# Two early units of the first expert between the attention stage and the routing plan, the first context in two transfers, and row numbers copied ahead of their wait

## The chip, the cores and the metric

The kernel runs on one core of one Trainium2 chip. The metric is the device time of one execution in microseconds (us). The engines are called PE (TensorE), DVE (VectorE), ACT (ScalarE), POOL (GpSimd) and SP (SyncE, which here only issues transfers and waits). The kernel before took 509.52 us, the median of three runs (506.81 to 514.49).

## What is computed

A gated cross-attention block is followed by a gated mixture of experts. There are 32 sequences of 112 tokens with 256 features (3584 tokens), and each sequence has a context of 375 rows. The reference, cut to what matters:

```python
x = x + tanh(g_xattn) * attention(layernorm(x), ctx)          # sigmoid scores, no softmax
h = layernorm(x)                                              # 3584 rows of 256
probs = softmax(h @ Wr); w, e = top_k(probs, 2)               # 8 experts
pos = rank of each assignment within its expert, in token order
keep = pos < 1024                                             # capacity
buf[e, pos] = h                                               # rows of each expert
out_e = (gelu(rms(buf) @ Wg[e]) * (rms(buf) @ Wu[e])) @ Wd[e] + buf
combined = h + sum over the 2 experts of w * out_e
overflow = any assignment of the token not kept -> row goes through a small dense FFN instead
x = x + tanh(g_ffn) * where(overflow, dense_ffn(h), combined)
```

## The kernel before

**Stage one, attention.** One loop over b = 0..31 handles one sequence (a "tile") per turn. SP loads x_sb (eight buffers, 112 KB each) and cx_sb (four buffers, 872 KB each: the context, its transpose and the transpose of x). DVE takes mean and variance (stats1, two tiles at a time), POOL computes the inverse root (power1), ACT writes the normalised row y_sb, and PE transposes it (turn_y), makes keys, queries, scores, values and output. PE's program order is turn_y(0), keys(0), queries(0), turn_y(1), then the loop. A second normalisation (stats2, args2, power2 on POOL, scales2, normal2 on ACT) gives the row in hrow. The weights of the value projection (wvn_sb, wv_sb, bv_sb) are loaded by ACT's own queue at the start and are wanted in turn b = 0 (semaphore const_in).

**Routing.** Tiles are routed in five groups, (0..5), (6..11), (12..17), (18..23), (24..31), numbered 0 to 4. Each group passes five parts on DVE: A (logits, the two best experts), N (counts), B (positions against the capacity), C (slot_i: each row's address in the DRAM table payload) and D (weights, and a_sc for the residual row base). PE adds ranks between N and B (ranks1) and between B and C (ranks2). Once C and D are done, POOL scatters every tile of the group with two indirect DMAs (scatter_rows, L440), and ACT makes `base` (make_base, L579), which SP stores to out (L308); base has two buffers, so a make_base waits for the store of two tiles before. Groups 0 to 2 are scattered inside the loop. Part D of group 3 runs in turn b = 31. LATE is 18: tiles 18..31 are scattered behind the loop, as are their bases.

**The plan.** After group 4, DVE turns the totals per expert (tot_ps) into numbers of units of 256 rows and their cumulated sums (L924 to L938), and signals plan_ok. PE, ACT, DVE, POOL and SP read loop bounds from it. SP then fills the unused end of an expert's last unit with pad rows (fill, L338, 544 KB, DRAM to DRAM), waits for all scatters (sc_out) and loads hg, one unit of 272 KB (load_unit, L357), always for the next unit.

**Stage two, experts.** For each unit PE transposes hg (next_hT, L1156), ACT and DVE split it into two parts (hgT, L649 and L944), PE makes gate and up (48 matmuls, L1037), ACT does gelu and DVE the product and the split (act), and PE makes down in four pieces (24 matmuls). In unit u, PE's order is gate_up(0), down(3) of the unit before, gate_up(1..3), next_hT of the next unit, down(0..2). In the first unit of each expert ACT and DVE also split the weights of the next expert (split_hi, split_lo). DVE weighs the unit before (yo, L956) once POOL has freed yo (yo_free); POOL's scatter (L471 to L482) waits for yo, copies the 256 row numbers from ring to sidx_now (L474) and adds yo to out with two indirect DMAs (L480). Then come extras (the last 16 columns of hg go to ring, L468, which frees hg) and landed (the adds have arrived). Behind experts 1, 3 and 5 stand the units of the dense FFN (fallback).

POOL's program at the seam between the stages is scatter_rows(18), power2(30), scatter_rows(19..31), wait for all base stores, extras(0), extras(1), wait for plan_ok. Its two issues of one tile take about 2.5 us.

## Time and profile before

| | before |
|---|---|
| median of three runs | 509.52 us |
| profiled execution, device time | 511.0 us |
| its span | 509.3 us |
| PE / PEld busy | 424.3 / 392.5 us (83% / 77%) |
| DVE / ACT / POOL busy | 292.9 / 242.0 / 224.9 us |
| chain that ended last, by engine | PE 53%, DVE 16%, DMA 15%, ACT 4%, POOL 3% |
| DMA | 79.62 MB, mean 156 GB/s |
| clock granted to PE, slices 16 to 19 of 40 (191 to 242 us) | 0.5 of full speed |

The page of the profile gives busy shares over the whole span, and the span cut into 40 slices of 12.7 us. The timeline gives single instructions in order, with the idle time ahead of them and what ended it in square brackets. The chain is the path of work and waits that ended last, followed backwards. In names, PEq, SPq or DVEq is the sequencer of that engine. A row of the timeline with "x2" merges two instructions of one line.

### The profile page before, as it was taken

What the parts mean: (1) busy time and instruction counts of PE and PEld (TensorE: products, weight loads), DVE (VectorE), ACT (ScalarE), POOL (GpSimd) and SP (SyncE); (2) the same over time, 40 slices, a digit from 0 to 9 for tenths busy, and PEclk for the clock granted to TensorE, in tenths of its full rate; (3) what the DMA queues carried; (4) which work ended last, traced back from release to release, by engine and by line L of the source; (5) the groups of instructions that cost most, each with busy time, mean ns of one, the idle gap of its engine ahead of it and who ended that gap; (6) DMA issues with size and microseconds to landing.
All of it is one profiled execution on the core that took longest, in us unless ns stands there. A gap on an engine that the chain in (4) does not pass through costs nothing.

```text
span 509.3 us, 10629 instructions
## 1 busy us (share of the span) xinstructions
PE 424.3 (83%) x3364; PEld 392.5 (77%) x3364; DVE 292.9 (58%) x926; ACT 242.0 (48%) x567; POOL 224.9 (44%) x294
## 2 busy tenths in 40 slices
PE   3999999998999990100999789999989999999990
PEld 2888878877888870100999789999979999899990
DVE  2245677686777774700647456576566484584550
ACT  3546665665666654020536344464444463363440
POOL 3033334475665756473035244443444252544442
PEclk9999999999999995555899899999999999999997
DMA  8478564697788663272375625655638335345241
GB/s 296 146 264 280 170 226 163 202 326 283 252 246 268 219 209 122 70 220 94 111 210 108 190 44 86 210 83 129 144 70 221 75 55 117 55 76 85 44 64 21
DMA packets 40411, 79.62 MB, mean 156 GB/s; under 512 B 5920, under 2 KB 26016, under 8 KB 40224
## 3 DMA queue, kind: packets, MB, share of 16 engines
q1 hardware_dynamic: 28112, 62.82, 38.1%
q0 software_dynamic: 11424, 15.41, 17.2%
q10 hardware_dynamic: 832, 0.86, 0.6%
q8 instruction: 21, 0.34, 0.3%
q14 instruction: 22, 0.18, 0.1%
HBM read 59.74 MB, written 24.63 MB: 166 GB/s over the span
## 4 chain that ended last, share of the span: by engine, by line
PE 53%; DVE 16%; DMA 15%; issue 6%; ACT 4%; POOL 3%; POOLq 1%; SPq 1%; DVEq 1%; ACTq 0%
PE bank L1037 50%; DMA out<-base 5%; DMA out<-yo,sidx_now 4%; DMA hg<-payload 3%; PE bank L1156 2%; ACT base L579 1%; DMA cx_sb<-cx 1%; DVE avT L741 1%; POOL out L480 1%; POOL payload L440 1%; DVE yo L956 1%; ACT hrow L567 1%; DMA out<-yo_fb,sidx_fb 1%; DVE bank L975 1%; DVE x L721 1%
## 5 line engine op out<-in xcount | busy, mean ns | idle before, releaser
L1037 PE MATMUL bank<-hgT,wg_sb 128*128 128x256 f32 x624 | 91.4, 283 | 5.1 <-DVE hgT L944 4.9
L480 POOL DMA_INDIRECT out<-yo,sidx_now x52 | 81.5, 1568 | 22.3 <-POOL sidx_now L474 14.4
L1037 PE MATMUL bank<-hgT,wu_sb 128*128 128x256 f32 x624 | 90.2, 281 | 0.0
L1037 PEld LDWEIGHTS bank<-hgT,wg_sb 128*128 128x128 f32 x624 | 81.2, 190 | 6.7 <-DVE hgT L944 4.8
L1037 PE MATMUL bank<-wd_sb,act 128*128 128x256 f32 x624 | 85.4, 285 | 0.7 <-DVE act L979 0.5
L1037 PEld LDWEIGHTS bank<-hgT,wu_sb 128*128 128x128 f32 x624 | 80.6, 190 | 0.0
L1037 PEld LDWEIGHTS bank<-wd_sb,act 128*128 128x128 f32 x624 | 77.7, 190 | 1.5 <-DVE act L979 1.3
L440 POOL DMA_INDIRECT payload<-hrow,slot_i x64 | 61.1, 954 | 38.2 <-issue 21.7
L660 ACT ACTIVATE gel<-bank 128x256 f32<-128x256 f32 x104 | 40.0, 384 | 79.7 <-PE bank L1037 75.6
L975 DVE TENSOR_TENSOR bank<-gel,bank 128x256 f32<-128x256 f32 x104 | 44.3, 426 | 48.6 <-ACT gel L660 44.9
L656 ACT ACTIVATE act<-bank 128x256 fp32r<-128x256 f32 x104 | 39.8, 383 | 37.0 <-DVE bank L975 36.0
L474 POOL COPY sidx_now<-ring 128x2 int32 x26 | 4.8, 185 | 117.7 <-DVE yo L956 114.8
L979 DVE TENSOR_TENSOR act<-bank,act 128x256 fp32r<-128x256 f32 x104 | 43.5, 419 | 17.1 <-ACT act L656 17.1
L1037 PE MATMUL bank<-z_sb,cx_sb 125*128 125x112 f32 x384 | 49.4, 280 | 0.0
L1156 PE MATMUL bank<-ident,hg 128*128 128x128 f32 x120 | 18.8, 280 | 34.7 <-DMA hg<-payload 34.5
L1037 PEld LDWEIGHTS bank<-z_sb,cx_sb 125*128 125x128 f32 x384 | 46.8, 196 | 0.1
L1037 PEld LDWEIGHTS bank<-wv_split,avT 128*112 128x112 f32 x192 | 24.1, 175 | 23.9 <-issue 12.7
L1156 PEld LDWEIGHTS bank<-ident,hg 128*128 128x128 f32 x120 | 13.9, 143 | 35.7 <-issue 30.7
L944 DVE TENSOR_TENSOR hgT<-bank,hgT 128x512 fp32r<-128x512 f32 x30 | 20.7, 690 | 33.6 <-ACT hgT L649 33.6
L1037 PE MATMUL bank<-wv_split,avT 128*112 128x264 f32 x192 | 31.6, 300 | 5.1 <-DVE avT L741 4.8
L956 DVE TENSOR_SCALAR yo<-bank,ring 128x256 f32<-128x256 f32 x52 | 22.8, 479 | 17.2 <-POOLq L488 11.5
L1037 PE MATMUL bank<-cx_sb,small_sb 128*64 128x375 f32 x128 | 29.1, 534 | 1.5 <-DMA cx_sb<-cx 1.5
(173 smaller groups left out, 681.9 us busy)
## 6 DMA issues: line engine op xcount, KB each, us to landing
cx_sb<-cx SPq DMA_DIRECT2D x32, 872.0 KB, 5.1
hg<-payload SPq DMA_DIRECT2D x30, 272.0 KB, 3.1
payload<-pad SPq DMA_DIRECT2D x8, 544.0 KB, 4.6
x_sb<-x SPq DMA_DIRECT2D x32, 112.0 KB, 5.0
out<-base SPq DMA_DIRECT2D x32, 112.0 KB, 3.5
raw_g<-wg SPq DMA_DIRECT2D x5, 512.0 KB, 5.7
raw_u<-wu SPq DMA_DIRECT2D x5, 512.0 KB, 6.5
raw_d<-wd SPq DMA_DIRECT2D x5, 512.0 KB, 7.2
```

The costliest lines, as they stand in the source:

```text
L440: gp.indirect_dma_start(out=payload, out_offset=bass.IndirectOffsetOnAxis(ap=slot_i[:, b, i:i + 1], axis=0), in_=hrow[:, b % HR, :], in_of ...
L480: gp.indirect_dma_start(out=out, out_offset=bass.IndirectOffsetOnAxis(ap=idx[:, i:i + 1], axis=0), in_=src[:, i, :], in_offset=None, compu ...
L567: sc.activation(hrow[:, t % HR, 0:HX], x1[:, t % 4, :], ACT.Identity, scale=rs2[:, t, 0:1], bias=nb2[:, t:t + 1]).then_inc(s["h_ok"], 1)
L579: sc.activation(base[:, t % 2, :], hrow[:, t % HR, 0:H], ACT.Identity, scale=a_sc[:, t:t + 1], bias=mv2[:, t, 0:1]).then_inc(s["base_ok"], 1)
L656: sc.activation(act[:, 0, f, :], bank[1 + f][:, UNIT:2 * UNIT], ACT.Copy).then_inc(hi_ok[f], 1)
L660: sc.activation(gel[:, f, :], bank[1 + f][:, 0:UNIT], ACT.Gelu).then_inc(gel_ok[f], 1)
L944: v.tensor_tensor(hgT[:, 1, :], bank[0][:], hgT[:, 0, :].bitcast(F32), ALU.subtract).then_inc(s["gT_ok"], 1)
L956: v.tensor_scalar(yo[:, i, :], bank[5 + i][:, 0:H], ring[:, bass.ds(slot, 1), i, e:e + 1].rearrange("p o w -> p (o w)"), None, ALU.mult).t ...
L975: v.tensor_tensor(bank[1 + f][:, UNIT:2 * UNIT], gel[:, f, :], bank[1 + f][:, UNIT:2 * UNIT], ALU.mult).then_inc(prod_ok[f], 1)
L979: v.tensor_tensor(act[:, 1, f, :], bank[1 + f][:, UNIT:2 * UNIT], act[:, 0, f, :].bitcast(F32), ALU.subtract).then_inc(act_ok[f], 1)
L1037: return t_e.matmul(o, l, r, start=first, stop=last)
L1156: last = t_e.transpose(bank[0][:, h * UNIT + i * 128:h * UNIT + (i + 1) * 128], hg[:, i, h * 128:(h + 1) * 128], ident[:])
```

## The change

It has four parts.

1. **Early units.** `unit(0)` and `unit(1)` of expert 0 run ahead of plan_ok on PE, ACT, DVE and SP. They hold payload rows 0 to 511 (GAP = 512), which must be final before group 4 is scattered: behind group 3, PE sums expert 0's rows so far (r_early), and DVE makes shift = max(0, 512 - r_early). Group 4's rows of expert 0 go `shift` places further back, and the totals of the plan are raised by shift; expert 0 has at least 3 units. The hole is filled with pad rows by a 544 KB transfer at the start (pad_in), for which POOL waits before turn 0.
2. **Order at the seam.** Part D of group 3 leaves turn b = 31 and stands between args2(30) and scales2(30). ACT runs normal2(28..31) together ahead of the bases of tiles 18..23; the bases of 24..31 are made inside ACT's unit(0), two behind each gelu. POOL runs power2(30) ahead of tile 18's scatter, extras(0) behind tile 24 and extras(1) behind tile 27. DVE's plan stands between unit(0) and unit(1). SP loads units 0 and 1 as soon as tiles 0..23 are scattered.
3. **Start.** The first context is loaded in two pieces: transposed parts first (976 columns, 488 KB), then tile 1's x, then the context itself (768 columns, semaphore cx0_in, for which values(0) waits). wvn, wv and bv move from ACT's queue to SP's, behind it.
4. **Row numbers.** In POOL's scatter, the copy to sidx_now no longer waits for yo; both adds do.

The core of the diff (the code of the unit functions is otherwise as before):

```diff
-PITCH = CAP + 2 * UNIT
+EARLY = 2
+GAP = EARLY * UNIT
+PITCH = CAP + GAP + 2 * UNIT
...
+EXTRAS_AT = {GROUPS[INNER][0]: 0, GROUPS[INNER][0] + 3: 1}
...
-            for t in range(0, XS, 2):
+            load_x(0)
+            sp.dma_start(cx_sb[:, 0, 3 * H:CX], cx[0, :, 3 * H:CX]).then_inc(cx_in[0], 16)
+            load_x(1)
+            sp.dma_start(cx_sb[:, 0, 0:3 * H], cx[0, :, 0:3 * H]).then_inc(s["cx0_in"], 16)
+            sp.dma_start(wvn_sb[:], wvn.rearrange("(k p) d -> p k d", p=128)).then_inc(s["const_in"], 16)
+            sp.dma_start(wv_sb[:, :, 0:H], wvT.rearrange("(k p) d -> p k d", p=128)).then_inc(s["const_in"], 16)
+            sp.dma_start(bv_sb[:, 0:H], bv).then_inc(s["const_in"], 16)
+            for t in range(2, XS, 2):
...
+            sp.dma_start(payload[0:GAP, :], pad[0:GAP]).then_inc(s["pad_in"], 16)
...
+            for i in range(HR):
+                sp.wait_ge(sc_out[i], 16 * 2 * len(range(i, GROUPS[INNER][0], HR)))
+            for g in range(EARLY):
+                load_unit(g, g * UNIT)
+            for t in range(GROUPS[INNER][0], B):
+                store_base(t)
             sp.wait_ge(s["plan_ok"], 1)
...
+            for t in range(LATE, B):
+                scatter_rows(t)
+                if t in EXTRAS_AT:
+                    extras(EXTRAS_AT[t])
...
             def scatter(g, n, src, idx, ready, done):
                 n1 = n + 1 if isinstance(n, int) else pool.snap(n + 1)
-                pool.wait_ge(ready[0], n1)
                 slot = pool.snap(g & 3)
                 own.link(gp.tensor_copy(idx[:], ring[:, bass.ds(slot, 1), :, W_ID - H:W_ID - H + 1]
                                         .rearrange("p o c w -> p (o c w)").bitcast(I32)))
                 for i in range(2):
-                    if i:
-                        pool.wait_ge(ready[i], n1)
-                        settle(pool, s["settled"])
+                    pool.wait_ge(ready[i], n1)
+                    settle(pool, s["settled"])
...
@@ ACT
+                    for t in bases[2 * f:2 * f + 2]:
+                        make_base(t)
...
+            next_hT(2)
+            unit(0, 0, bases=tuple(range(GROUPS[INNER][0], B)))
+            unit(1, 0, 1)
             act_e.wait_ge(s["plan_ok"], 1)
@@ DVE
+                if j == INNER - 1:
+                    own.link(v.tensor_scalar(gap[:, 0:1], r_early, -1.0, float(GAP), ALU.mult, ALU.add))
+                    own.link(v.tensor_scalar(shift[:, 0:1], gap[:, 0:1], 0.0, None, ALU.max))
...
+                if j == INNER:
+                    own.link(v.tensor_tensor(cslot[:, 0:g, :], ranks, shift[0:S, 0:E].unsqueeze(1).to_broadcast([S, g, E]), ALU.add))
...
             args2(30)
+            part_D(INNER - 1)
             scales2(30)
...
+            own.put(v.tensor_tensor(tot_i[:], tot_f[:], shift[:], ALU.add))
+            own.link(v.scalar_tensor_tensor(nun_i[:], tot_f[:], float(UNIT - 1), shift[:], ALU.add, ALU.add))
             own.link(v.tensor_single_scalar(nun_i[:], nun_i[:], 8, ALU.logical_shift_right))
@@ PE
             next_hT(0)
+            pe.wait_ge(s["w_split"], 6)
+            unit(0, 0, 0, None)
+            unit(1, 0, 0, 0)
+            pe.wait_ge(s["plan_ok"], 1)
```

How the order moves at the seam, first on SP, behind the loads of expert 2's weights. Before, sixteen bases (tiles 16 to 31), the fills and then the first hg:

```order
L308 DMA out<-base 112x256 x16
L336 TENSOR_LOAD tot_i
L338 DMA payload<-pad 16x8704
L361 TENSOR_LOAD n_i
L357 DMA hg<-payload 128x544
```

After:

```order
L325 DMA out<-base 112x256 x8
L353 DMA hg<-payload 128x544 x2
L325 DMA out<-base 112x256 x8
L365 TENSOR_LOAD tot_i
L367 DMA payload<-pad 16x8704
L384 TENSOR_LOAD n_i
L353 DMA hg<-payload 128x544
```

Two loads of hg now stand in the middle of the bases, and the third hg, not the first, stands behind the fills.

On POOL, from the last turn of the loop to the plan's first reading. Before:

```order
L440 DMA payload<-hrow,slot_i 20224x272 x2
L425 TENSOR_TENSOR rs<-arg,exph 112x4
L440 DMA payload<-hrow,slot_i 20224x272 x26
L468 COPY ring<-hg 128x32 x2
L499 TENSOR_LOAD cum_i
```

After:

```order
L451 TENSOR_TENSOR rs<-arg,exph 112x4
L466 DMA payload<-hrow,slot_i 24320x272 x14
L488 COPY ring<-hg 128x32
L466 DMA payload<-hrow,slot_i 24320x272 x6
L488 COPY ring<-hg 128x32
L466 DMA payload<-hrow,slot_i 24320x272 x8
L524 TENSOR_LOAD cum_i
```

The root of the last two tiles (rs) left its place behind tile 18's two scatters, and the two copies that need hg now stand among the scatters of group 4.

On DVE, behind part D of group 4 (a_sc is its last row). Before, the plan comes first and hgT behind it:

```order
L837 SCALAR_TENSOR_TENSOR a_sc<-w,sdr 112x8
L88 ISA
L924 CAST tot_i<-bank 128x9
L925 TENSOR_SCALAR nun_i<-bank 128x9
L926 TENSOR_SCALAR nun_i<-nun_i 128x9
```

After:

```order
L867 SCALAR_TENSOR_TENSOR a_sc<-w,sdr 112x8
L92 ISA
L1018 COPY tot_f<-bank 128x9
L956 TENSOR_TENSOR hgT<-bank,hgT 128x512
L987 TENSOR_TENSOR bank<-gel,bank 128x256
L991 TENSOR_TENSOR act<-bank,act 128x256
L987 TENSOR_TENSOR bank<-gel,bank 128x256
...
L956 TENSOR_TENSOR hgT<-bank,hgT 128x512
L991 TENSOR_TENSOR act<-bank,act 128x256
L1022 TENSOR_TENSOR tot_i<-tot_f,shift 128x9
L1023 SCALAR_TENSOR_TENSOR nun_i<-tot_f,shift 128x9
```

The plan (tot_i, nun_i and what follows) moved behind all of unit 0's rows, the split of unit 1's hgT among them.

## Rows read from the trace of the kernel before

**Rows 1.** Chain that ended last, at the seam: start us, us, what.

```profile
233.30 2.61 DMA payload<-hrow,slot_i
...
237.24 2.71 DMA hg<-payload
...
242.73 7.14 PE bank L1037 x48
```

**Rows 2.** Timeline of POOL: start us, us, instruction, idle before and what ended it.

```profile
192.76 0.94 POOL L440 DMA_INDIRECT payload<-hrow,slot_i  x1 [3.82 <-DVEq L838]
...
194.97 1.05 POOL L425 TENSOR_TENSOR rs<-arg,exph 112x4 f32<-112x4 f32 x1
...
214.61 0.94 POOL L440 DMA_INDIRECT payload<-hrow,slot_i  x1 [6.18 <-DVEq L838]
```

**Rows 3.** Timeline of DVE, from part D of group 3 to the plan.

```profile
188.99 0.17 DVE L826 COPY hrow<-ids_i 112x6 int32<-112x6 int32 x1
...
191.72 0.17 DVE L837 SCALAR_TENSOR_TENSOR a_sc<-w,sdr 112x6 f32<-112x6 f32 x1
192.21 0.43 DVE L721 TENSOR_TENSOR x<-bank,x_sb 112x264 f32<-112x264 f32 x1 [0.33 <-DVE a_sc L837]
...
193.43 0.25 DVE L730 TENSOR_SCALAR arg<-mv 112x2 f32<-112x2 f32 x1
...
199.35 0.17 DVE L760 TENSOR_TENSOR fct<-rs,sdr 112x8 f32<-112x8 f32 x1 [3.06 <-ACT hrow L567]
...
213.57 0.17 DVE L837 SCALAR_TENSOR_TENSOR a_sc<-w,sdr 112x8 f32<-112x8 f32 x1
...
215.98 0.16 DVE L936 CAST n_i<-nun 128x8 int32<-128x8 f32 x1
```

**Rows 4.** Timeline of PE: the end of the attention loop.

```profile
190.13 0.68 PE L1037 MATMUL bank<-bv_sb,zs 125*112 125x264 f32 x2
```

**Rows 5.** Timeline of ACT: two pairs of bases, and unit 0's first gelu.

```profile
213.83 1.09 ACT L579 ACTIVATE base<-hrow,mv,a_sc 112x256 f32<-112x256 f32 x2 [10.69 <-DVEq L838]
216.40 1.18 ACT L579 ACTIVATE base<-hrow,mv,a_sc 112x256 f32<-112x256 f32 x2 [1.48 <-DMA out<-base]
...
245.67 0.39 ACT L660 ACTIVATE gel<-bank 128x256 f32<-128x256 f32 x1 [3.80 <-PE bank L1037]
```

**Rows 6.** Instructions of line L338 (fills) and of tile base: transfers to landing.

```profile
DMA to landing us min/median/max: 4.1/4.7/6.4
...
DMA to landing us min/median/max: 1.9/1.9/4.8
```

**Rows 7.** Timeline of PE: first matmuls of units 1, 2 and 3, two later waits.

```profile
252.27 0.86 PE L1037 MATMUL bank<-hgT,wg_sb 128*128 128x256 f32 x6
...
261.13 0.86 PE L1037 MATMUL bank<-hgT,wg_sb 128*128 128x256 f32 x6
...
270.60 0.96 PE L1037 MATMUL bank<-hgT,wg_sb 128*128 128x256 f32 x6
...
288.87 0.66 PE L1156 MATMUL bank<-ident,hg 128*128 128x128 f32 x4 [2.85 <-DMA hg<-payload]
...
380.68 0.66 PE L1156 MATMUL bank<-ident,hg 128*128 128x128 f32 x4 [0.67 <-DMA hg<-payload]
```

**Rows 8.** Windows, behind PE's wait that ended at 288.87: stretch, busy us by engine, PEclk, DMA share, GB/s.

```profile
291.00:292.00 1.00, 1.00 (x7) 1.00 (x6) 0.22 (x1) 0.00 (x0) 0.00 (x0) 0.50 0.79 228
```

**Rows 9.** Timeline of POOL: the first add of the last unit, behind the copy.

```profile
499.24 1.58 POOL L480 DMA_INDIRECT out<-yo,sidx_now  x1 [0.97 <-POOL sidx_now L474]
```

**Rows 10.** Timelines of the start, DVE and PE.

```profile
4.41 0.43 DVE L708 BATCH_NORM_STATS2 stat<-x_sb 112x6 f32<-112x256 f32 x1
...
7.04 0.60 PE L1052 MATMUL bank<-ident,y_sb 112*128 112x112 f32 x2 [7.04 <-ACT y_sb L535]
8.59 1.52 PE L1037 MATMUL bank<-cx_sb,small_sb 128*64 128x375 f32 x4 [0.94 <-DMA cx_sb<-cx]
...
25.31 0.68 PE L1037 MATMUL bank<-bv_sb,zs 125*112 125x264 f32 x2
```

More of the change, by code:

```diff
@@ L45 @@
 LAST = [b0 + g - 1 for b0, g in GROUPS]
-PART_AT = {LAST[j] + 4 + i: (p, j) for j in range(INNER) for i, p in enumerate(("A", "N", "B", "C", "D"))}
+PART_AT = {LAST[j] + 4 + i: (p, j) for j in range(INNER) for i, p in enumerate(("A", "N", "B", "C", "D"))
+           if LAST[j] + 4 + i < B - 1}
 RANK1_AT = {LAST[j] + 6: j for j in range(INNER)}
@@ L201, in build @@
         n_i = sb("n_i", [128, E], I32)
+        gap = sb("gap", [128, 2])
+        shift = sb("shift", [128, E + 1])
+        least = sb("least", [128, E + 1])
+        cslot = sb("cslot", [S, GM, E])
         fend_f = sb("fend_f", [128, 1])
@@ L411, in _ @@
             own.put(gp.memset(hrow[:, :, H:PAY], 0.0))
+            own.put(gp.memset(shift[:], 0.0))
+            own.put(gp.memset(least[:, 1:E + 1], 2.0))
+            own.put(gp.memset(least[:, 0:1], 3.0))
             own.put(gp.memset(scan1[:], 0.0))
@@ L444, in _ @@
             power1(2)
+            pool.wait_ge(s["pad_in"], 16)
             own.restart()
@@ L491, in _ @@
             pool.sem_inc(s["fyo_free"], 1)
-            extras(0)
-            extras(1)
             own.restart()
@@ L649, in next_hT, with unit @@
                 sc.activation(hgT[:, 0, :], bank[0][:], ACT.Copy).then_inc(s["gT_hi"], 1)
-            def unit(u, cut, nxt=None):
+            def unit(u, cut, nxt=None, bases=()):
                 u1 = u + 1 if isinstance(u, int) else act_e.snap(u + 1)
@@ L921, in _ @@
             own.restart()
-            dve.wait_ge(s["tot_ps"], 1)
-            own.put(v.tensor_copy(tot_i[:], r_tot[:, 0:E + 1]))
-            own.link(v.tensor_scalar(nun_i[:], r_tot[:, 0:E + 1], float(UNIT - 1), None, ALU.add))
-            own.link(v.tensor_single_scalar(nun_i[:], nun_i[:], 8, ALU.logical_shift_right))
-            own.put(v.memset(cum[:, :, 0:1], 0.0))
-            own.link(v.tensor_scalar(nun[:], nun_i[:], 2.0, None, ALU.max))
-            own.link(v.tensor_copy(cum[:, 0, 1:E + 1], nun[:, 0:E]))
-            step, at = 1, 0
-            while step < E:
-                own.put(v.tensor_copy(cum[:, 1 - at, 1:step + 1], cum[:, at, 1:step + 1]))
-                own.link(v.tensor_tensor(cum[:, 1 - at, step + 1:E + 1], cum[:, at, step + 1:E + 1], cum[:, at, 1:E + 1 - step], ALU.add))
-                step, at = 2 * step, 1 - at
-            own.put(v.tensor_copy(cum_i[:], cum[:, at, :]))
-            own.put(v.tensor_copy(n_i[:], nun[:, 0:E]))
-            own.link(v.tensor_scalar(fend_f[:], nun_i[:, E:E + 1], float(len(FBLOCKS)), None, ALU.max))
-            own.link(v.tensor_copy(fend_i[:], fend_f[:]))
-            own.wait()
-            dve.sem_inc(s["plan_ok"], 1)
             def next_hT(n1):
@@ L1003, in lower_fallback @@
                 v.tensor_tensor(act_fb[:, 1, :], bank[7][:, UNIT:2 * UNIT], act_fb[:, 0, :].bitcast(F32), ALU.subtract).then_inc(s["fact_ok"], 1)
+            dve.wait_ge(s["tot_ps"], 1)
+            own.put(v.tensor_copy(tot_f[:], r_tot))
             next_hT(1)
+            unit(0, 0, None)
+            own.wait()
+            own.put(v.tensor_tensor(tot_i[:], tot_f[:], shift[:], ALU.add))
+            own.link(v.scalar_tensor_tensor(nun_i[:], tot_f[:], float(UNIT - 1), shift[:], ALU.add, ALU.add))
+            own.link(v.tensor_single_scalar(nun_i[:], nun_i[:], 8, ALU.logical_shift_right))
+            own.put(v.memset(cum[:, :, 0:1], 0.0))
+            own.link(v.tensor_tensor(nun[:], nun_i[:], least[:], ALU.max))
+            own.link(v.tensor_copy(cum[:, 0, 1:E + 1], nun[:, 0:E]))
+            step, at = 1, 0
+            while step < E:
+                own.put(v.tensor_copy(cum[:, 1 - at, 1:step + 1], cum[:, at, 1:step + 1]))
+                own.link(v.tensor_tensor(cum[:, 1 - at, step + 1:E + 1], cum[:, at, step + 1:E + 1], cum[:, at, 1:E + 1 - step], ALU.add))
+                step, at = 2 * step, 1 - at
+            own.put(v.tensor_copy(cum_i[:], cum[:, at, :]))
+            own.put(v.tensor_copy(n_i[:], nun[:, 0:E]))
+            own.link(v.tensor_scalar(fend_f[:], nun_i[:, E:E + 1], float(len(FBLOCKS)), None, ALU.max))
+            own.link(v.tensor_copy(fend_i[:], fend_f[:]))
+            own.wait()
+            dve.sem_inc(s["plan_ok"], 1)
+            unit(1, 0, 0, 1)
             cut, lo = 0, 0
```

86 lines of the change are left out of this document (42 added, 44 removed).

## The prediction

> **What bounds the kernel now.** I read the page's clock by slices first (the table above), then the chain of waits over the seam, then the timelines of POOL, DVE, ACT and PE there. The kernel is bound by PE in both stages, except in a hole between them: the clock stands at 0.5 in four slices there. The attention loop's last matmul ends at 190.13 + 0.68 = 190.81 us [rows 4], and the first expert matmul starts at 242.73 [rows 1], so PE lies idle for 51.9 us but for a few small ones. In the hole two chains run one behind the other. DVE routes group 4 from 199.35 to 213.57 + 0.17 = 213.74 [rows 3]. Then POOL scatters its eight tiles, 16 issues from 214.61 [rows 2] to 233.30 [rows 1], one each (233.30 - 214.61) / 15 = 1.246 us. Landing, load, transposes and hgT take the rest. DVE's plan is short and hidden (213.74 to about 216.6: the last row shown starts at 215.98 and two small ones follow [rows 3]). In the expert stage a unit costs 261.13 - 252.27 = 8.86 us where nothing waits, 72 matmuls of 0.117 and 0.44 of transposes; from unit 2 to 3 it was 270.60 - 261.13 = 9.47, with 0.6 of a wait for yo [rows 7].
>
> **Does the change do the same work?** No. Two units of 256 rows can run early only if expert 0 has 512 rows in tiles 0..23. I ran the reference's own router on its inputs and counted: 429 rows of expert 0 in tiles 0..23, 689 in all, 26 units in total, and expert 0 has three of them. So shift is 512 - 429 = 83, the raised total is 689 + 83 = 772, and (772 + 255) >> 8 is 4 units, not 3: 768 rows would have fitted. The changed kernel computes 27 units. Small noise on the router's logits moves the 772 by one or two rows, so I hold the fourth unit for nearly certain. It costs a full 8.86 us.
>
> **The seam, step by step.**
> - End of stage one. Part D of group 3 is gone from turn 31; it took 188.99 to 191.89, 2.90 us [rows 3]. DVE's add_x(31) then starts at PE's end, 190.86 instead of 192.21, and args2(30) ends 1.47 us later (192.21 to 193.68 [rows 3]), at 192.3. POOL's root no longer waits behind tile 18's two issues (192.76 to 194.95 [rows 2]); it takes 1.05, to 193.5. It is covered by D, 192.4 to 195.3. scales2 follows, and ACT's two hrow (a pair costs 1.09, as the pairs of bases do [rows 5]) end at 196.7, since the bases now come behind them. Part A of group 4 starts at 196.75 instead of 199.35: -2.6. With the one added link of part C (cslot, the neighbouring links take 0.25), D ends at 213.74 - 2.6 + 0.27 = 211.4.
> - First hg. POOL starts tile 18 when D of group 3 is done plus 0.87 (191.89 to 192.76 [rows 2, 3]), at 196.2. Tiles 18..23 are twelve issues, the last at 196.2 + 11 x 1.246 = 209.9. It lands 2.61 later [rows 1], hg(0) starts 0.3 later, at 212.8 (an estimate: before it was 237.24 - 235.91 = 1.3, with the plan's numbers to be loaded in between), and from there to the first expert matmul it is 242.73 - 237.24 = 5.49 [rows 1]: PE starts unit 0 at 218.3, 24.4 us earlier than before.
> - Unit 0. ACT's first gelu comes 245.67 - 242.73 = 2.94 behind [rows 1, 5], at 221.3. Behind each gelu stand two bases. Pairs of bases follow at 216.40 - 213.83 = 2.57 us, since each waits for the store of the pair before [rows 5]. So the pairs start at 221.7, 224.2, 226.8 and 229.4, and ACT is free for unit 1's hgT at 230.5. ACT's and DVE's halves take 0.6 and 0.7, and unit 1 starts on PE at about 232, against 218.3 + (252.27 - 242.73) = 227.8 at unit 0's own pace before [rows 1, 7]. DVE's plan, now queued behind unit 0's last act (232.3), takes 2.7: plan_ok at 235.0.
> - Scatters of group 4. Tile 24 starts at 211.4 + 0.87 = 212.3; extras(0) makes POOL wait for hg(0), 212.8 + 2.7 = 215.5. Six issues, extras(1), and eight more put the last issue at 232.6, landing at 235.2, about 0.7 us ahead of before (233.30 + 2.61 = 235.9 [rows 1]). Both chains meet at 235.
> - The new wait. SP issues the pad fills behind plan_ok. Before, they ran under the scatters and cost nothing; now that cover is gone. A fill lands in 4.1 to 6.4, median 4.7 [rows 6]. So tail_in is there at 240.0, hg(2) goes out at 240.5 and lands at 243.3, behind the second fill. PE has finished unit 1's gate and up at 232 + 54 x 0.117 = 238.3 and waits 5 us. What is queued behind that wait on PE are unit 1's down(0..2).
> - Unit 2. Transposes and 18 downs are 2.5 us at the full clock (0.44 + 18 x 0.117) and 5.0 at half, from 243.4: 245.9 to 248.4. A wait of 2.85 us was followed by a stretch at 0.50, that is 1.2 GHz [rows 7, 8], and this wait is longer, so I take 247.5. The Trainium skill ("TensorE: Matmul & The Clock Gate", Part 1) says an idle array falls to half rate and only sustained work brings it back; by that rule unit 2 would start at 248.4, by the row alone between the two.
> - Sum. The fourth unit lies behind: expert 1 starts at 247.5 + 2 x 8.86 + 0.6 = 265.8, against 270.60 before [rows 7]. **The seam gives -4.8 us**: -13.7 by the early units, +8.9 by the fourth unit. Bounds: -1.8 (fills at 6.4, half clock) to -9.8 (fills still hidden, unit 2 at 242.5).
>
> **Row numbers.** At the last unit the copy (0.18) and the 0.97 behind it stand between yo and the add [rows 9]; perhaps 0.3 for the wait itself remains, so it saves about 0.9. Inside the stage it is 0.7 (an estimate: the gap there is shorter). It counts only where the add is on the path: the last unit and the one before (-1.0), the wait for hg at the second fallback, 0.67 [rows 7], a late yo behind it (0.7), and a little at the first fallback (0.3). Elsewhere PE covers it. **-2.7 us**, bounds -1 and -4.
>
> **Start.** Statistics of tile 1 began at 4.41, the first transpose at 7.04, and keys(0) at 8.59, held 0.94 by its context [rows 10]. With 488 KB instead of 872 KB the context comes near 5. But tile 1's x stands behind those 488 KB, and both tiles' statistics are needed for the first transpose. Between 4.4 and 8.5 the context's 872 KB and ACT's 850 KB came in, some 420 KB per us; 488 KB are 1.2, so x(1) comes near 5.3, so the transpose is at 7.9 and keys(0) behind it at 8.6. **0.0 us**, bounds -0.3 and +0.8. The Trainium skill ("DMA: Bandwidth & Descriptors", Queues, rings and completion order) has each DMA engine take descriptors in ring order and alternate between queue rows; by it the weights moved off ACT's queue no longer take turns with the context, but x(1) pays for standing third, which is what my sum has. The 544 KB of pads land near 21 us; POOL needs them for its first sum, and the output that wants this sum ran at 25.31 [rows 10], so they cost nothing (if they landed at 27, 2 us).
>
> **Total.** 509.3 - 4.8 - 2.7 + 0.0 = 501.8 us of span. The span lies 0.2 under the median of the runs, so I forecast 502.0.
>
> **Rivals.**
> - *Fills stay hidden.* If the stores of bases came faster than by 2.57 a pair, the plan would be out some 5 us earlier, and only the scatters' landing at 235.2 would hold hg(2): unit 2 at 242.5, total 497. Against it: the cadence is measured beside the same scatters. Chance 0.15.
> - *The bases pace unit 0 more slowly.* The store of a base has landed in 1.9 in the median but in 4.8 at worst [rows 6], and hg loads now run among them. At 4.8 each of three waits is 2.9 longer, plan and unit 2 are 8.7 later (256.2): 501.8 + 8.7 = 510.5, a little slower than before. It decides from 2.5 us more per pair. Against it: before, the pairs kept near 2.6 beside the same scatters [rows 5]. Chance 0.08.
> - *No fourth unit* (my count off by four rows): 502 - 8.9 = 493. Chance 0.03.
> - *The early units don't start early* (PE waits for the plan after all, by a wait I overlook): the 13.7 is lost and the fourth unit still paid, 502 + 13.7 = 515.7. A delay of 7.5 us undoes the whole gain. Against it: no wait ahead of unit(0) in the diff hangs on the plan. Chance 0.06, and over 519.7 only with a late start on top.
> - The forecast, 498.5 to 506: chance 0.68.
>
> **How the numbers follow.** Two per cent, about what a measurement of this kernel can tell from no change, is 10.2 us: faster means under 499.3. That is nearly all of the first rival, all of the third, and the lower edge of the forecast (0.07): 0.25. Slower by over 2% keeps 0.04. Same: 0.71. The range leaves out the far rivals: 496.5 to 507.5.
>
> **What would show it.** In the changed profile: 27 units (gelu x108 and adds x54); the first expert matmul near 218; four pairs of bases between gelus 2.6 apart; hg(2) issued about 5 us behind plan_ok, with PE waiting 4 to 6 us there and the clock at 0.5 behind it; fills issued near 235; expert 1's first matmul near 266; the copy to sidx_now ahead of yo; keys(0) at 8.3 to 9.4. I would be wrong if hg(2) goes out within 2 us of the scatters' landing, if unit 0 starts later than 222, or if the expert stage behind unit 4 no longer keeps 8.86.

## The result, and the profile after

The changed kernel took 507.37 us, the median of 20 runs (504.25 to 511.74), against 511.95 for the kernel before in the same comparison (20 runs, 506.81 to 517.46). The ratio is 0.9924 with a 95% interval of 0.99 to 0.9947: 3.9 us of 511.95, between 2.7 and 5.1. The forecast had been 7.5 us of 509.52. Here and below, a median is that of all executions, and a ratio leaves out single slow ones, which lie more than 1.5% above the fastest of their kernel. The verdict by 2% is "same", as forecast as the likeliest, and the time lies at the upper end of the range.

The profiled execution took 504.25 us with a span of 502.5, against 511.0 and 509.3 before. That is close to the 501.8 of the sum, but it flatters the forecast: it is the fastest of the 20, and part of its lead comes from the start of the kernel, where the next section shows that it is chance.

The page of the changed kernel:

```profile
PE 432.2 (86%) x3442; PEld 401.2 (80%) x3442; DVE 297.6 (59%) x941; ACT 243.8 (49%) x576; POOL 228.5 (45%) x301
...
PEclk9999999999999995579799889999999999999996
...
PE 60%; DVE 13%; DMA 11%; issue 6%; ACT 3%; POOL 2%; SPq 1%; POOLq 1%; DVEq 0%; ACTq 0%
...
L507 POOL DMA_INDIRECT out<-yo,sidx_now x54 | 85.2, 1579 | 59.5 <-DVE yo L968 48.5
...
L678 ACT ACTIVATE gel<-bank 128x256 f32<-128x256 f32 x108 | 41.3, 383 | 85.6 <-PE bank L1073 83.6
```

PE is busy for 432.2 us, 7.9 more than before, in a shorter span. 54 adds and 108 gelu are 27 units: the fourth unit of expert 0 is there. Two slices stand at a clock of 0.5 instead of four, and the share of PE in the chain rose from 53% to 60%, that of DMA fell from 15% to 11%.

The timeline of PE over the seam (start us, us, instruction, idle before and what ended it; line numbers have moved by some 36):

```profile
187.09 0.68 PE L1073 MATMUL bank<-bv_sb,zs 125*112 125x264 f32 x2
...
212.82 1.11 PE L1195 MATMUL bank<-ident,hg 128*128 128x128 f32 x4 [9.33 <-DMA hg<-payload]
215.44 1.62 PE L1073 MATMUL bank<-hgT,wg_sb 128*128 128x256 f32 x6 [1.50 <-DVE hgT L956]
...
229.33 0.97 PE L1073 MATMUL bank<-hgT,wg_sb 128*128 128x256 f32 x6 [2.17 <-DVE hgT L956]
...
241.77 1.12 PE L1195 MATMUL bank<-ident,hg 128*128 128x128 f32 x4 [5.87 <-DMA hg<-payload]
242.54 3.36 PE L1073 MATMUL bank<-wd_sb,act 128*128 128x256 f32 x18
245.73 0.86 PE L1073 MATMUL bank<-hgT,wg_sb 128*128 128x256 f32 x6
...
252.39 2.37 PE L1073 MATMUL bank<-wd_sb,act 128*128 128x256 f32 x18
...
263.45 0.86 PE L1073 MATMUL bank<-hgT,wg_sb 128*128 128x256 f32 x6
...
282.92 1.11 PE L1195 MATMUL bank<-ident,hg 128*128 128x128 f32 x4 [4.23 <-DMA hg<-payload]
```

The chain over the same stretch (start us, us, what):

```profile
207.05 2.59 DMA payload<-hrow,slot_i
...
209.98 2.80 DMA hg<-payload
...
219.27 2.29 DMA out<-base
...
222.29 1.92 DMA out<-base
...
224.94 1.93 DMA out<-base
...
232.90 3.95 DMA payload<-pad
...
237.27 4.46 DMA hg<-payload
...
274.63 1.22 SPq L311
```

The attention loop ends at 187.09 + 0.68 = 187.77, where it had been 190.81 [rows 4]. Measured from there, so that the loop's own time drops out, forecast and trace stand side by side:

| us behind the loop's end | before | forecast | after |
|---|---|---|---|
| hg(0) starts (tiles 0..23 scattered) | | 22.0 | 22.21 |
| first expert matmul | 51.92 | 27.5 | 27.67 |
| unit 1 | 61.46 | 41.2 | 41.56 |
| fills issued (end of SP's reading of the plan) | hidden | 44.2 to 44.7 | 45.13 |
| PE's wait for hg(2) | none | 5 | 5.87 |
| unit 2 | 70.32 | 56.7 | 57.96 |
| expert 1's first matmul | 79.79 | 75.0 | 75.68 |

The last row is the seam's result: 79.79 - 75.68 = 4.1 us gained, where -4.8 had been forecast. The second profiles of the two kernels, which follow below, give 80.29 and 76.41, 3.9 us. What PE does behind its wait is seen in the windows of that stretch (stretch, busy us by engine, granted clock, DMA share, GB/s):

```profile
241.00:242.00 1.00, 0.23 (x1) 0.23 (x2) 0.00 (x0) 0.00 (x0) 0.00 (x0) 0.50 0.22 38
242.00:243.00 1.00, 1.00 (x6) 1.00 (x6) 0.00 (x0) 0.08 (x1) 0.39 (x2) 0.50 0.00 0
243.00:244.00 1.00, 1.00 (x7) 1.00 (x7) 0.45 (x1) 1.00 (x3) 0.00 (x0) 0.50 0.00 0
244.00:245.00 1.00, 1.00 (x7) 1.00 (x7) 1.00 (x3) 1.00 (x3) 0.00 (x0) 0.62 0.76 207
```

The clock is at its lower level (1.2 GHz) for 3 us. The 18 matmuls of down last 3.36 us there; the same 18 last 2.37 in the next unit, at 252.39, where PE had not waited. From transposes to unit 2 it is 245.73 - 241.77 = 3.96, between the forecast's 2.5 and 5.0 and near its choice of 4.1.

### The profile page after: what moved, and what is told of

Same layout as the page of the kernel before. It is cut to its first block, busy times and chain, and to the rows that moved or that the text cites. A ratio compares the mean times of both kernels' runs of the same rounds, so it can differ in the third digit from the quotient of the medians.

```text
span 502.5 us, 10877 instructions
## 1 busy us (share of the span) xinstructions
PE 432.2 (86%) x3442; PEld 401.2 (80%) x3442; DVE 297.6 (59%) x941; ACT 243.8 (49%) x576; POOL 228.5 (45%) x301
## 4 chain that ended last, share of the span: by engine, by line
PE 60%; DVE 13%; DMA 11%; issue 6%; ACT 3%; POOL 2%; SPq 1%; POOLq 1%; DVEq 0%; ACTq 0%
PE bank L1073 57%; DMA out<-yo,sidx_now 3%; DMA out<-base 3%; DMA hg<-payload 2%; PE bank L1195 2%; POOL payload L466 2%; DVE avT L764 1%; ACT base L601 1%; DMA x_sb<-x 1%; DMA payload<-pad 1%; DMA out<-yo_fb,sidx_fb 1%; PE bank L1088 1%; DVE x L744 1%; DVE stat L748 1%; ACT avT L582 1%
## 5 line engine op out<-in xcount | busy, mean ns | idle before, releaser
L507 POOL DMA_INDIRECT out<-yo,sidx_now x54 | 85.2, 1579 | 59.5 <-DVE yo L968 48.5
L1073 PE MATMUL bank<-hgT,wg_sb 128*128 128x256 f32 x648 | 95.8, 285 | 7.3 <-DVE hgT L956 7.2
L1073 PE MATMUL bank<-hgT,wu_sb 128*128 128x256 f32 x648 | 94.6, 283 | 0.0
L1073 PEld LDWEIGHTS bank<-hgT,wg_sb 128*128 128x128 f32 x648 | 85.3, 193 | 8.7 <-DVE hgT L956 6.9
L1073 PE MATMUL bank<-wd_sb,act 128*128 128x256 f32 x648 | 89.3, 287 | 1.3 <-DVE act L991 1.2
L1073 PEld LDWEIGHTS bank<-hgT,wu_sb 128*128 128x128 f32 x648 | 84.6, 192 | 0.0
L1073 PEld LDWEIGHTS bank<-wd_sb,act 128*128 128x128 f32 x648 | 81.6, 193 | 2.1 <-DVE act L991 2.1
L987 DVE TENSOR_TENSOR bank<-gel,bank 128x256 f32<-128x256 f32 x108 | 46.1, 427 | 51.1 <-ACT gel L678 47.5
L674 ACT ACTIVATE act<-bank 128x256 fp32r<-128x256 f32 x108 | 41.2, 382 | 36.5 <-DVE bank L987 35.5
L991 DVE TENSOR_TENSOR act<-bank,act 128x256 fp32r<-128x256 f32 x108 | 45.3, 419 | 21.1 <-ACT act L674 21.1
L956 DVE TENSOR_TENSOR hgT<-bank,hgT 128x512 fp32r<-128x512 f32 x31 | 21.4, 690 | 22.8 <-ACT hgT L667 22.6
L968 DVE TENSOR_SCALAR yo<-bank,ring 128x256 f32<-128x256 f32 x54 | 23.6, 480 | 16.1 <-POOLq L515 8.6
L667 ACT ACTIVATE hgT<-bank 128x512 fp32r<-128x512 f32 x31 | 18.5, 598 | 24.8 <-PE bank L1195 23.6
```

The costliest lines, as they stand in the source:

```text
L507: gp.indirect_dma_start(out=out, out_offset=bass.IndirectOffsetOnAxis(ap=idx[:, i:i + 1], axis=0), in_=src[:, i, :], in_offset=None, compu ...
L667: sc.activation(hgT[:, 0, :], bank[0][:], ACT.Copy).then_inc(s["gT_hi"], 1)
L674: sc.activation(act[:, 0, f, :], bank[1 + f][:, UNIT:2 * UNIT], ACT.Copy).then_inc(hi_ok[f], 1)
L956: v.tensor_tensor(hgT[:, 1, :], bank[0][:], hgT[:, 0, :].bitcast(F32), ALU.subtract).then_inc(s["gT_ok"], 1)
L968: v.tensor_scalar(yo[:, i, :], bank[5 + i][:, 0:H], ring[:, bass.ds(slot, 1), i, e:e + 1].rearrange("p o w -> p (o w)"), None, ALU.mult).t ...
L987: v.tensor_tensor(bank[1 + f][:, UNIT:2 * UNIT], gel[:, f, :], bank[1 + f][:, UNIT:2 * UNIT], ALU.mult).then_inc(prod_ok[f], 1)
```

## The experiments

Each kernel was timed beside the kernel before. "Ratio" is to those runs; intervals are 95%. Relative places in the traces are given from the end of the attention loop, as above.

### 1. The two kernels again

The changed kernel, unchanged, in the first batch:

> The changed kernel once more, beside the three edits below, so that they can be compared on one chip. Its ratio to the kernel before was 0.992. The start is the point: in its first profile the attention loop's last matmul ended at 187.8 us, against 190.8 before, although keys(0) started 0.9 later (9.49 against 8.59). Theory P (phase): the matmuls of the first 25 us ran at half pace until about 16 us in the one profile and until about 23 in the other, and where this flips varies from run to run; then this profile can end the loop anywhere from 187 to 192. Theory S (start edit): the new loading order causes the gain; then it ends at 187.8 again, within 0.5.

Ratio 0.9884 (0.9843 to 0.9925), median 506.54. The intervals of the two comparisons overlap between 0.99 and 0.9925. Its loop ended at 189.36, PE waited 5.13 us for hg(2), and the span was 504.2.

The kernel before, as a candidate against itself:

> The kernel before, once more, for its own scatter: a second profile and its time against itself. The ratio is 1.00 within 0.4%. If the phase of the clock in the first 25 us is by chance, the loop's end need not be 190.8 again but lies between 188 and 192; if the wait for hg behind expert 2's weights (2.85 us before, 4.1 to 4.9 in all profiles of the changed kernel) belongs to the changed kernel, it is 2.9 here again, and if it is scatter, it is nearer 4.

Ratio 1.0016 (0.9977 to 1.0055). Its profile had a span of 506.6 and a loop that ended at 186.54, though nothing was changed: 4.3 us earlier than in [rows 4]. So one profile's span says little about the 4 us in question, and two spans may not be subtracted from each other. PE's timeline shows why. At the start of the span keys(0), keys(1), keys(2) and keys(3) of the kernel before, in this execution:

```profile
8.27 1.52 PE L1037 MATMUL bank<-cx_sb,small_sb 128*64 128x375 f32 x4 [0.45 <-DMA cx_sb<-cx]
13.25 1.52 PE L1037 MATMUL bank<-cx_sb,small_sb 128*64 128x375 f32 x4
19.73 0.85 PE L1037 MATMUL bank<-cx_sb,small_sb 128*64 128x375 f32 x4
24.89 0.85 PE L1037 MATMUL bank<-cx_sb,small_sb 128*64 128x375 f32 x4
```

The same four matmuls last 1.52 us or 0.85. The doubling of the pace comes before 19.73 here (queries(1), at 16.09, already ran at 0.68 us where they take 1.17 in [rows 10]'s profile); in the profile of [rows 10] the third keys, at 22.88, still lasted 1.35. In that profile the fourth came at 28.54, here at 24.89: 3.65 us of the 4.3. In all fourteen profiles of this document the fourth keys start between 24.89 and 29.57, and the loop ends 160.3 to 162.6 us behind them. What is left of a span behind the loop's end can be compared: 318.5 and 320.1 us in the two profiles of the kernel before, 314.7 and 314.8 in the two of the changed one.

### 2. Is the seam's gain what remains when the other parts go back?

The row numbers as before, in the changed kernel:

```diff
             def scatter(g, n, src, idx, ready, done):
                 n1 = n + 1 if isinstance(n, int) else pool.snap(n + 1)
+                pool.wait_ge(ready[0], n1)
...
                 for i in range(2):
-                    pool.wait_ge(ready[i], n1)
-                    settle(pool, s["settled"])
+                    if i:
+                        pool.wait_ge(ready[i], n1)
+                        settle(pool, s["settled"])
```

> The changed kernel with the row numbers copied behind the wait for yo, as before. My forecast gave this edit 2.7 us, so it would say 2.7 slower than the changed kernel. Rival: the 0.5 us between copy and add is the cost of issuing an indirect transfer and stays whether the copy is early or late, so from yo's start to the add it is 1.4 against 1.3; then the time is within 0.7 us, and only the last unit's add comes 0.5 later.

Ratio 0.9898 (0.9864 to 0.9933), against 0.9884 and 0.9924 with the edit. The median, 507.75, is 1.2 us above the 506.54 of the changed kernel in the same batch, and the difference of the two means is 0.1 to 2.5 us (95%, from the single runs). The same edit alone in the kernel before (the opposite diff):

> The kernel before with the row numbers copied ahead of their wait, alone. My forecast: 2.7 us faster. The measured gap from yo to the add, 1.43 us in the profile before and 1.29 in the changed kernel's, says 0.14 a unit where it counts and 0.6 at the last: under 1 us, ratio 0.998 to 1.00, not to be told from nothing.

Ratio 0.998 (0.9941 to 1.0019): 1.0 us, within its uncertainty, which by itself reaches from 3.0 us faster to 1.0 slower. Both comparisons point the same way, to about 1 us; the 2.7 of the forecast lies beyond the far end of the first interval and within the second. The timeline of POOL shows why there is little to gain. With the copy behind its wait, in the changed kernel with 27 units (first add of unit 1, then of the last unit):

```profile
250.74 0.19 POOL L503 COPY sidx_now<-ring 128x2 int32 x1 [7.40 <-DVE yo L970]
251.44 1.57 POOL L509 DMA_INDIRECT out<-yo,sidx_now  x1 [0.51 <-POOL sidx_now L503]
...
495.20 1.57 POOL L509 DMA_INDIRECT out<-yo,sidx_now  x1 [0.57 <-POOL sidx_now L503]
```

And in the changed kernel, the first add of unit 1, then the last unit:

```profile
249.72 1.57 POOL L507 DMA_INDIRECT out<-yo,sidx_now  x1 [6.78 <-DVE yo L968]
...
491.36 0.18 POOL L502 COPY sidx_now<-ring 128x2 int32 x1 [2.58 <-DMA out<-yo,sidx_now]
492.49 1.57 POOL L507 DMA_INDIRECT out<-yo,sidx_now  x1 [0.94 <-DVE yo L968]
```

DVE's yo started at 249.99 and 248.42 in these two, so from yo to the add it is 1.45 us with the old order and 1.30 with the new. Only 0.15 went: about the copy itself. The rest stays between wait and add. In the last unit it is 1.61 with the old order (yo at 493.59) and 1.36 with the new (yo at 491.13): 0.25. The kernel before, with its 26 units, has 2.00 there (yo at 497.24, add at 499.24 [rows 9]), but with this edit alone it has 1.75, again 0.25 less; the rest of the way from 2.00 to 1.36 came with the number of units and not with the copy. In the last unit of the changed kernel the copy still waits 2.58 us, for the adds of the unit before; but these free yo for DVE too, so copy and yo now run side by side.

The loading order of the start as before, in the changed kernel (the pads stay at the start):

```diff
-            load_x(0)
-            sp.dma_start(cx_sb[:, 0, 3 * H:CX], cx[0, :, 3 * H:CX]).then_inc(cx_in[0], 16)
-            load_x(1)
...
-            for t in range(2, XS, 2):
+            for t in range(0, XS, 2):
...
+            act_e.dma_start(wvn_sb[:], wvn.rearrange("(k p) d -> p k d", p=128)).then_inc(s["const_in"], 16)
```

> The changed kernel with the loading order of the start as before (whole first context, value weights on ACT's queue; the pads stay). Theory P (phase of the clock): keys(0) comes back to 8.6 us, 0.6 to 0.9 earlier than in the changed kernel's profiles (9.2 to 9.5), and the loop's end lies anywhere between 188 and 191, since four profiles of one start gave 187.8, 189.4, 189.4 and 190.7; the time is 0 to 1 us faster than the changed kernel or the same. Theory S (the start edit gains 1.5 to 3): the loop ends near 191 and the kernel is 1.5 to 3 us slower than the changed one.

Ratio 0.9915 (0.9881 to 0.995), inside both comparisons of the changed kernel. keys(0) did not come back to 8.6: it started at 9.84, held 1.99 us by its context. And the new start alone in the kernel before:

> The kernel before with the new loading order at the start, alone (no pads). My forecast: 0.0 us, bounds -0.3 and +0.8. keys(0) near 9.3 us, since x of tile 1 comes behind the first piece of the context; ratio 0.999 to 1.002. If the first profile after was typical, 3 us faster, ratio 0.994.

Ratio 0.9956 (0.9912 to 1.0001): something between 4.5 us and nothing. Its trace gives no earlier place: keys(0) started at 9.27, against 8.27 and 8.59 in two profiles of the kernel before. What it has is a doubling of the pace before its third keys, at 20.86, and with it a loop that ends at 187.35. Whether the new start makes the early doubling likelier isn't settled: with it, the third keys ran at the full pace at 20.97 in the changed kernel's profile, but in the seven others of the changed kernel with this start they came only at 22.6 to 23.9; with the old start they came once at 19.73, at the full pace, and at 22.5 to 23.2 in the three other profiles. Loop ends were 187.8, 189.4, 189.4, 190.1, 190.7, 190.1, 192.2, 188.9 and 187.4 with the new start (mean 189.5), and 190.8, 186.5, 189.6 and 190.1 with the old one (mean 189.3).

So the start gives nothing that these runs can tell from zero, the copy about 1 us, and the seam makes most of the measured gain. The reordering at the seam (part 2 of the change) was not run without the early units, so how the 4.1 us divide between these two isn't shown.

### 3. The fourth unit

The changed kernel with a planner's constant that lets expert 0 keep three units; the last four rows of expert 0 are left out of the computation:

```diff
-            own.link(v.scalar_tensor_tensor(nun_i[:], tot_f[:], float(UNIT - 1), shift[:], ALU.add, ALU.add))
+            own.link(v.scalar_tensor_tensor(nun_i[:], tot_f[:], float(UNIT - 5), shift[:], ALU.add, ALU.add))
```

> The changed kernel with the count of units rounded up from four rows less (the constant 255 in the plan's shift is 251): expert 0 has 3 units and the last 4 of its 772 rows are left out of the computation. Theory: the fourth unit costs a full 8.9 us, so this is 8.9 us faster than the changed kernel (ratio to before near 0.975). Rival: the unit hides part of a later wait (the load behind expert 2's weights), then 5 to 7 us.

Ratio 0.9738 (0.9686 to 0.979), median 498.96: 7.6 us under the changed kernel of the same batch. The same without leaving anything out: the experts 0 and 3 change places on hand-over, since expert 3 has its 512 rows in tiles 0..23. The shift is 0, the hole isn't needed and the units are 26.

```diff
+    turn = [3, 1, 2, 0, 4, 5, 6, 7]
+    for name in ("L0_ffn_norm_w", "L0_ffn_Wg", "L0_ffn_Wu", "L0_ffn_Wd"):
+        a[name] = a[name][turn]
+    a["L0_ffn_Wr"] = a["L0_ffn_Wr"][:, turn]
```

> The changed kernel with experts 0 and 3 in each other's place (weights, norms and router columns are handed over in that order; nothing is left out). The first expert then has 1024 rows by tile 23, so shift is 0 and it has 4 units as before: 26 units in all. Theory: the fourth unit of expert 0 was the price of shift, so this is as much faster than the changed kernel as leaving out 4 rows was (7.6 us, ratio to before near 0.974). Rival: the extra unit comes from the plan's other numbers, then there is no gain.

Ratio 0.9752 (0.9705 to 0.98), median 501.02: 0.9924 - 0.9752 = 0.0172 of 512, 8.8 us, by the one comparison of the changed kernel, and 6.8 by the other. Both runs agree with a full unit of 8.86 us, though the swapped kernel was timed in another batch than the changed one, and its one profile shows only 3.9 us behind the loop's end (310.8 against 314.7); 1.2 of the missing 5 are a longer wait for hg at the first fallback (5.45 against 4.23), the rest was not followed. The change gives back two thirds of what it wins at the seam to four rows too many.

### 4. The fills behind the plan

The plan ahead of hgT and unit 0 on DVE, and on SP plan and fills ahead of the stores of bases 24..31:

```diff
@@ SP
                 load_unit(g, g * UNIT)
-            for t in range(GROUPS[INNER][0], B):
-                store_base(t)
             sp.wait_ge(s["plan_ok"], 1)
...
             fill(1)
+            for t in range(GROUPS[INNER][0], B):
+                store_base(t)
@@ DVE, next_hT(1) and unit(0, 0, None) move behind plan_ok
```

> The changed kernel with DVE's plan ahead of unit 0, where DVE waited 5.8 us for hgT, and SP's two pad fills right behind the load of unit 1, ahead of the bases 24..31. Theory: the 5.9 us wait of PE for the third hg is made by plan, then fill, then load; without it hg(2) hangs on the last scatter only (230.0 + 2.6, load 2.7, so 235.7 us), PE keeps its full clock and unit 2 starts near 238.3 instead of 245.7: 7.4 us faster than the changed kernel. Rival: the fills hold up the bases' stores and the load of unit 1, unit 0 gets 3 us longer, and 4 us or less is gained.

Ratio 0.9849 (0.9804 to 0.9894), median 504.3: 2.2 us under the changed kernel of the batch, with intervals of the two ratios that overlap. Behind the loop's end the profile is 2.9 us shorter (311.8). PE's wait at the third hg is gone, and yet only about half of it reaches the end. PE's timeline of this kernel shows the new places of it:

```profile
228.68 0.97 PE L1072 MATMUL bank<-wd_sb,act 128*128 128x256 f32 x6 [1.99 <-DVE act L991]
231.63 1.65 PE L1072 MATMUL bank<-wd_sb,act 128*128 128x256 f32 x6 [1.98 <-DVE act L991]
234.78 1.65 PE L1072 MATMUL bank<-hgT,wg_sb 128*128 128x256 f32 x6 [1.50 <-DVE hgT L956]
...
242.67 0.60 PE L1194 MATMUL bank<-ident,hg 128*128 128x128 f32 x4
...
245.23 0.85 PE L1072 MATMUL bank<-hgT,wg_sb 128*128 128x256 f32 x6
```

and ACT's:

```profile
221.62 1.08 ACT L601 ACTIVATE base<-hrow,mv,a_sc 112x256 f32<-112x256 f32 x2
226.81 1.09 ACT L601 ACTIVATE base<-hrow,mv,a_sc 112x256 f32<-112x256 f32 x2 [3.55 <-DMA out<-base]
```

The fills, issued at 218.46, now lie ahead of the stores: the first store lands 4.46 us after its issue (2.29 in the chain after), the second pair of bases waits 3.55 us, and unit 1 starts 44.1 us behind the loop's end (190.71) instead of 41.6. The chain of waits there went from base to base. Unit 2 stands at 54.5, against 58.0.

So the pair of base buffers was next. Four buffers instead of two, in the changed kernel, with the plan where the change has it:

```diff
-        base = sb("base", [S, 2, H])
+        base = sb("base", [S, 4, H])
...
-                until(act_e, base_out[t % 2], 16 * (t // 2))
+                until(act_e, base_out[t % 4], 16 * (t // 4))
```

> The changed kernel with four buffers for base instead of two; nothing else. Theory: unit 0 is paced by the stores of the bases (pairs 2.65 us apart in the profile after). With four buffers ACT waits for none or one of them, unit 1 starts 2 to 3 us earlier, plan_ok comes as much earlier, and hg(2) lands near 238 instead of 241.8, bounded by the last scatter (232.7 + 0.3 + 2.7 = 235.7 at least): 2 to 3.5 us faster than the changed kernel. Rival: unit 0 is held by something else (the half clock), under 1 us.

Ratio 0.9836 (0.9792 to 0.988), median 503.89. ACT's pairs now follow at 1.5 us (223.11, 224.67, 226.18, 227.70), with no wait for a store. Unit 1 starts 230.06 - 192.17 = 37.9 us behind the loop's end, 3.7 sooner than in the changed kernel. But the chain:

```profile
234.49 5.84 DMA payload<-hrow,slot_i
...
241.66 2.86 DMA hg<-payload
```

The fills came sooner too, at 233.64, and met the last scatters: the last of them needed 5.84 us to land, where the scatter of [rows 1] needed 2.61. PE waited 7.93 us for hg(2) (at 244.56), and of the 3.7 us by which unit 1 leads the changed kernel, 1.6 are left at these transposes (52.4 behind the loop's end against 54.0) and 0.3 at the next ones (256.10 - 192.17 = 63.9 against 64.3), behind a longer stretch at the low clock. Expert 1 starts 0.3 us sooner (75.35 against 75.68). The batches' ratios give 2.5 us (0.9884 - 0.9836), within the uncertainty of both, and the trace shows only 0.3 of it up to here.

### 5. The three together

Swap, plan first and four buffers:

> Three edits together: the experts swapped (26 units), DVE's plan and SP's fills ahead of the bases, and four base buffers. If they add up: 7.6 for the unit and 4 to 7 for the wait at the third hg, of which the plan's place alone gave 2.2; so 11 to 14 us faster than the changed kernel, 493 to 496 us, ratio to before 0.960 to 0.967. If the fills hold up the stores again, only 9 to 10 faster.

Ratio 0.9576 (0.9531 to 0.9621), median 492.13, complete in its work and 15 us faster than the changed kernel. From the swap alone (0.9752) to this it is 9.0 us, where the two order edits gave about 2 each by their medians and ratios (3.8 and 4.5 if the changed kernel's other ratio, 0.9924, is taken). The traces are firmer. Expert 1 starts 72.15 us behind the loop's end here and 76.62 in the swapped kernel, 4.5 sooner; singly the plan's place gave 2.8 there and the buffers 0.3. PE and chain:

```profile
228.63 0.97 PE L1072 MATMUL bank<-hgT,wg_sb 128*128 128x256 f32 x6 [1.02 <-DVE hgT L956]
...
238.09 1.12 PE L1194 MATMUL bank<-ident,hg 128*128 128x128 f32 x4 [2.89 <-DMA hg<-payload]
```

```profile
231.11 2.59 DMA payload<-hrow,slot_i
...
235.03 3.01 DMA hg<-payload
```

So together they give some 1.4 us more than their sum at the seam, not 5. The mechanism is to be seen: the fills are done long before the last scatters, which land in 2.59 us again, and their delay of the stores is absorbed by the two further buffers. hg(2) goes out 1.3 us behind the landing, held by the scatters alone. Its transposes come 6.3 us earlier than in the swapped kernel (244.37), 1.2 of that by the loop's end; 0.6 is lost again up to expert 1, where PE stands a little longer at the low clock (4.19 us for 18 downs, 3.99 there). The other 4.1 us of the 9.8 between the two spans build up behind expert 1's first matmul, above all at the two fallback units, and weren't followed further; nothing here shows that the two edits cause them.

At last the same with tile 1's x ahead of the first context:

> The fastest combination so far (swapped experts, plan and fills first, four base buffers; 492.1 us, ratio 0.958) with tile 1's x loaded ahead of the first piece of the context. Theory: the first transpose waits for x(1) (statistics at 6.3 us against 4.4); then it starts near 7.1 instead of 8.7 and keys(0) near 7.7 instead of 9.2: 1.5 us faster if the clock's phase does not eat it, ratio 0.955. Rival: PE's pace in the first 25 us is set by when the clock rises, and the earlier start is lost in it: under 0.5 us.

Ratio 0.9655 (0.9602 to 0.9708), not faster. keys(0) did start at 7.88, 1.3 us sooner than the 9.18 of the version above, and the loop nevertheless ended at 189.25 instead of 188.85. What PE wins in its first 10 us shows nowhere behind the doubling of its pace. The difference of the two ratios (0.0079, 4 us) has no place in the two spans (491.1 and 492.3) and stays open.

## Why the prediction was right or wrong

**Same work?** Right: 27 units, and the fourth costs 7 to 9 us where 8.86 was put.

**The seam: right in its mechanism, 0.7 us too large.** Forecast -4.8, measured -4.1 in the trace. Each step stands within 0.5 us of its place up to unit 1. Part A of group 4, and with it D (208.25 + 0.17 - 187.77 = 20.65 behind the loop's end, forecast 20.6), came as worked out from the removed part D and the moved root. Pairs of bases came 3.0, 2.65 and 2.67 apart, not 2.57, since hg(1) now runs among their stores. The fills are exposed as said: plan_ok, fill, hg, then PE. hg(2) itself took 4.46 us against the 2.8 assumed: the second fill, issued at 234.3, needed 5.5 us and was in flight for half of it. That is the 1.2 us by which unit 2 is later than forecast; from there to expert 1 nothing waited, where 0.6 had been allowed for yo.

**Row numbers: the step that failed.** "Inside the stage it is 0.7 (an estimate: the gap there is shorter)". I took the gap between the copy's end and the add as something that goes with the copy. It stays between the end of the wait and the add, whether the copy lies there or not: 0.15 us were saved per unit, not 0.7, and 0.25 at the last, not 0.9. Added over the places at which the add was on the path, that is some 1 us, not 2.7, and the two comparisons of whole kernels say about 1 too.

**What the sum left out.** PE's wait for hg at the first fallback, behind expert 1, had been credited with a gain of 0.3. It grew: 4.23 us here and 2.85 before. In the four profiles of kernels without early units it is 2.85, 3.69, 3.83 and 3.46, in the ten with them 4.09 to 5.45, each longer than any of the four; the means are 3.5 and 4.5. About 1 us of it is thus the change's. Part of the way can be seen on SP, which issues expert 4's weights ahead of this hg. Here and before:

```profile
274.63 1.22 SPq L311 DMA_DIRECT2D cx_sb<-wu  x1
```

```profile
281.97 0.47 SPq L294 DMA_DIRECT2D cx_sb<-wu  x1
```

That one issue takes 0.47 us in all four profiles without early units and 0.59 to 1.32 in the ten with them; from the first of these issues to that of hg it is 2.8 us before and 3.8 here. Why it takes longer isn't shown. With this the terms close: 4.1 for the seam, about 1 for the row numbers and -1 here are 4.1 us (an estimate from these rows), where 7.5 had been forecast and 3.9 was measured.

**Start: the sum of 0.0 held, not its working.** Tile 1's x was there at 6.32, not at 5.3:

```profile
6.32 0.43 DVE L731 BATCH_NORM_STATS2 stat<-x_sb 112x6 f32<-112x256 f32 x1 [1.76 <-DMA x_sb<-x]
```

The first transpose was at 8.95 and keys(0) at 9.49, 0.9 later than the 8.6 forecast and just outside the 8.3 to 9.4 named for it. It cost nothing that can be measured, since the doubling of PE's pace, which moves the fourth keys by more than 4 us from run to run, outweighs it: that the sum came out is luck as much as working. What the sum should have had is not another value but a spread: the loop's end moved between 186.5 and 190.8 in two profiles of the same kernel, and to 192.2 in one of the others. The pads, too, kept POOL's first sum waiting until 21.93; it ended the second one at 22.86, and the output that needs it ran at 22.91 without a wait of PE: covered, but with nothing to spare.

**The baseline.** 509.52 was the median of three runs; over 20 it is 511.95. 2.4 us of the 5.4 between 502.0 and 507.37 are this. The forecast also took the span for the time ("the span lies 0.2 under the median"). A profiled execution's time lies 1.7 us above its own span (511.0 and 509.3, 504.25 and 502.5), so a span of 501.8 was a time of 503.5; the profiled execution before merely happened to lie 1.5 above the median of the three. The lower bound of the seam, -1.8, isn't what its two conditions give either: 1.7 for the fill and 0.9 for the clock leave -2.2.

**The rivals.** The early units started early, and there is a fourth unit. The rival in which the fills stay hidden had its mechanism named rightly (the plan out sooner), but its price was too good. With the plan ahead of unit 0 the wait is gone, and 2.2 us came of it instead of 5, since the fills then hold the stores of the bases: the second rival's mechanism (a store of 4.8 us) takes over. With four buffers the stores did come faster than by 2.57 a pair (1.5), as this rival had it, and still the fills were not hidden: they met the last scatters, and PE's wait grew to 7.93 us. I had priced each rival as if the others didn't move.

## What to carry to other kernels

When data-dependent padding is bought for an earlier start, count the rounded size first: here 4 rows too many cost a whole unit, 8.9 of 13 us, and renaming the experts took it back. A background transfer (the fills) has to be placed against all that lands beside it. Two edits to a queue can be worth more together than singly, because part of each one's gain was lost in what the other removes (here 2.8 and 0.3 us alone and 4.5 together at the seam); whole kernels timed six at a time don't tell this from noise, places in the trace do. And a copy that is taken ahead of a wait saves its own duration, not the gap to the instruction behind it.
